# Score tiles of two heads, and a projection with masked weights and its bias on TensorE

### What does this kernel compute?

```python
y = _dcnv3_core(xp, offset, mask)        # 16 groups, 9 taps, bilinear, masked
return y @ w_out + b_out                 # then: x + gamma1 * _ln(y, ln1_g, ln1_b)
...
a, v = _attn_scores(xw, qkv_w, qkv_b)    # windows of 64 tokens, 8 heads of 32 channels
a = jax.nn.softmax(a + bias[None], axis=-1)
out = jnp.einsum('bhnm,bhmd->bhnd', a, v)
xf = jnp.fft.rfft(xw, axis=-2, norm='ortho')
xf = jnp.concatenate([xf.real, xf.imag], axis=-2)     # 66 spectral tokens
af, vf = _attn_scores(xf, qkv_w, qkv_b)
af = jax.nn.softmax(af, axis=-1)
outf = jnp.einsum('bhnm,bhmd->bhnd', af, vf)
# ... inverse transform, out + xr, projection, residual, MLP
```

### What was edited?

In the sampling ScalarE copies both halves as they are. TensorE projects both, with two copies of the projection's weights that hold zeros where the other half counts, after a product of one row of ones and the bias. ScalarE copies the result out of PSUM and adds the epsilon to the variance, both of which VectorE did. In the spectral stage a score product takes two heads over 64 rows. ScalarE writes a key copy for each of the two over all 128 rows, with a scale and a bias that are zero for the other head's rows. The spatial scores then lie in parts of three banks, and VectorE adds their position bias in three instructions. Hunks that follow from these are left out.

```diff
-        bo_bc = sb("bo", [PIX, C])
+        wo_half = sb("wo_half", [P, 2, KC, C])
+        ones = sb("ones", [1, PIX])
+        bo_sb = sb("bo", [1, C])
+        eps = sb("eps", [PIX, 1])
...
-        yT = sb("yT", [P, 2, PIX, KC])
+        yT = sb("yT", [P, 2, 2, PIX, KC])
...
+            for t in range(2):
+                v.tensor_scalar(wo_half[:, t].rearrange("p k n -> p (k n)"), wo_sb[:].rearrange("p k n -> p (k n)"), sides[:, t:t + 1],
+                                None, ALU.mult).then_inc(halved, 1)
...
-            def join(g, q):
-                v.wait_ge(y_halved, g + 1)
-                v.scalar_tensor_tensor(out=turned(q), in0=half_of(q, 1), scalar=sides[:, 1:2], in1=turned(q), op0=ALU.mult,
-                                       op1=ALU.add).then_inc(y_taken, 1)
-
-            def take(g, q):
-                v.wait_ge(o_made, g + 1)
-                v.tensor_tensor(tok[:, q % 4], o_ps[0:PIX, q % 2, 0:C], bo_bc[:], ALU.add).then_inc(o_taken, 1)
-
             def measure(g, q):
-                v.wait_ge(o_taken, g + 1)
+                v.wait_ge(copied, g + 1)
                 v.bn_stats(stats[:, q % 2], tok[:, q % 4]).then_inc(statted, 1)
...
-            def guard(g, q):
-                v.wait_ge(aggred, g + 1)
...
-                    do(join, -1)
...
-                    do(take, -2)
                     tap(5)
                     do(measure, -2)
                     tap(6)
                     do(gather_up, -2)
                     tap(7)
-                    do(guard, -2)
...
+            def copy_out(g, q):
+                act.wait_ge(o_made, g + 1)
+
+                wait(act, scaled, g - 3)
+                wait(act, added, g - 3)
+                act.activation(tok[:, q % 4], o_ps[0:PIX, q % 2, 0:C], ACT.Copy).then_inc(copied, 1)
+
+            def guard(g, q):
+                act.wait_ge(aggred, g + 1)
+                act.activation(mv[:, q % 2, 1:2], mv[:, q % 2, 1:2], ACT.Identity, bias=eps[:]).then_inc(var_ready, 1)
...
-                act.activation(turned(q), half_of(q, 0), ACT.Identity, scale=sides[:, 0:1]).then_inc(y_halved, 1)
+                act.activation(yT[:, q % 2].rearrange("p t (b y) c -> p b t (y c)", b=2),
+                               y_ps[:, q % 2, :, 0:2 * KC * SIDE].rearrange("p b (t e) -> p b t e", t=2), ACT.Copy).then_inc(y_taken, 1)
...
-                    for step, d in ((exp, 3), (weigh, 3), (load_om, 5), (take, 0), (evict, 2)):
+                    for step, d in ((exp, 3), (weigh, 3), (load_om, 5), (copy_out, -2), (take, 0), (guard, -3), (evict, 2)):
...
-                wait(pe, o_taken, g - 1)
+                wait(pe, copied, g - 1)
+                to = o_ps[0:PIX, q % 2, 0:C]
+                pe.matmul(to, ones[:], bo_sb[:], start=True, stop=False)
                 for c in range(KC):
-                    ins = pe.matmul(o_ps[0:PIX, q % 2, 0:C], yT[:, q % 2, :, c], wo_sb[:, c], start=(c == 0), stop=(c == KC - 1))
+                    for t in range(2):
+                        ins = pe.matmul(to, yT[:, q % 2, t, :, c], wo_half[:, t, c], start=False, stop=(c == KC - 1 and t == 1))
                 ins.then_inc(o_made, 1)
...
-        kB = sb("kB", [P, 2, KC, QH, ALL])
+        kB = sb("kB", [P, 2, KC, 2, ALL])
+        two_sb = sb("two", [P, 2])
+        bk_sb = sb("bk", [P, KC, 2])
...
+        def space_of(t, c):
+
+            if t == 0:
+                return s_ps[:, c * 2 * WTOK:(c + 1) * 2 * WTOK]
+            return f_ps[:, 1 - c, 4 * FT:4 * FT + 2 * WTOK]
+
+        def turned_head(h):
+
+            c, t, u = h // QH, h // 2 % 2, h % 2
+            return t * QH + c * 2 + u
...
-            pool.memset(kB[:], 0.0).then_inc(zeroed, 1)
             pool.memset(half[:], -0.5).then_inc(zeroed, 1)
-            pool.wait_ge(zeroed, 2)
+            pool.wait_ge(zeroed, 1)
...
+            for c in range(KC):
+                v.tensor_scalar(bk_sb[:, c], two_sb[:], bq_sb[:, 2 + c:3 + c], None, ALU.mult).then_inc(made, 1)
...
                     wait(v, p_made, (n - 1) * 4 + 2)
-                    v.tensor_tensor(a.rearrange("p h m -> p (h m)"), s_ps[:], rel[:].rearrange("p h m -> p (h m)"),
-                                    ALU.add).then_inc(soft, 1)
+                    flat, lean = [b.rearrange("p (c t u) m -> p c t (u m)", c=KC, t=2) for b in (a, rel[:])]
+                    v.tensor_tensor(flat[:, :, 0], s_ps[:, 0:KC * 2 * WTOK].rearrange("p (c e) -> p c e", c=KC), lean[:, :, 0], ALU.add)
+                    for c in range(KC):
+                        ins = v.tensor_tensor(flat[:, c, 1], space_of(1, c), lean[:, c, 1], ALU.add)
+                    ins.then_inc(soft, 1)
...
-                    for h in range(QH):
-                        a, b = h * HD, h * HD + HD
-                        ins = act.activation(kB[a:b, k, c, h], src[a:b], ACT.Identity, bias=bq_sb[a:b, j:j + 1])
+                    for u in range(2):
+                        ins = act.activation(kB[:, k, c, u], src, ACT.Identity, bias=bk_sb[:, c, u:u + 1], scale=two_sb[:, u:u + 1])
                     ins.then_inc(g_taken, 1)
...
                     pe.wait_ge(g_taken, n * G + QKV + 4)
                     wait(pe, soft, soft_at(n - 1, SPACE, 1))
+                    wait(pe, soft, soft_at(n - 1, 2, 2))
                     hold(pe, pe_passed)
-                    for w in range(2):
-                        for c in range(KC):
-                            a = w * WTOK
-                            ins = pe.matmul(s_ps[a:a + WTOK, c * QH * WTOK:(c + 1) * QH * WTOK], qT[:, k, c, a:a + WTOK],
-                                            kB[:, k, c, :, a:a + WTOK], start=True, stop=True)
+                    for c in range(KC):
+                        for w in range(2):
+                            for t in range(2):
+                                a, rows = w * WTOK, slice(t * P // 2, (t + 1) * P // 2)
+                                ins = pe.matmul(space_of(t, c)[a:a + WTOK], qT[rows, k, c, a:a + WTOK],
+                                                kB[rows, k, c, :, a:a + WTOK], start=True, stop=True, skip_group_check=True)
                 else:
 
-                    wait(pe, soft, soft_at(n, 1, 2) if job == 2 else soft_at(n - 1, 2, 2))
+                    wait(pe, soft, soft_at(n, 1, 2) if job == 2 else soft_at(n, SPACE, 1))
+                    hold(pe, pe_passed)
                     for c in range(KC):
-                        a = P + (job - 1) * FT
-                        ins = pe.matmul(f_ps[0:FT, c, 0:QH * FT], qT[:, k, c, a:a + FT], kB[:, k, c, :, a:a + FT],
-                                        start=True, stop=True)
+                        for t in range(2):
+                            a, rows = P + (job - 1) * FT, slice(t * P // 2, (t + 1) * P // 2)
+                            ins = pe.matmul(f_ps[0:FT, t, c * 2 * FT:(c + 1) * 2 * FT], qT[rows, k, c, a:a + FT],
+                                            kB[rows, k, c, :, a:a + FT], start=True, stop=True, skip_group_check=True)
                 ins.then_inc(scored, 1)
...
-                    ins = pe.matmul(p_ps[0:FT, w, h * WTOK:(h + 1) * WTOK], sf[:, w, h], idft_sb[:], start=True, stop=True)
+                    ins = pe.matmul(p_ps[0:FT, w, h * WTOK:(h + 1) * WTOK], sf[:, w, turned_head(h)], idft_sb[:], start=True, stop=True)
...
+    given["twos"] = np.tile(np.repeat(np.eye(2, dtype=np.float32), P // 4, axis=0), (2, 1))
```

More of the change, by code:

```diff
@@ L7 @@
 from contextlib import ExitStack
+import itertools
 import numpy as np
@@ L652, in dcn_sample @@
         approved = sem("approved")
-        y_halved = sem("y_halved")
+        copied = sem("copied")
+        halved = sem("halved")
         y_taken = sem("y_taken")
         o_made = sem("o_made")
-        o_taken = sem("o_taken")
         statted = sem("statted")
@@ L671, in dcn_sample @@
         cells = wt_ps[0:PIX].rearrange("p (x e) -> p x e", e=P)[:, 0:SPAN, 0:ROW]
[L673 to L679, removed]
         def patch(k):
@@ L770, in body @@
                         fold_back(*ahead)
-            for dst, src in ((id_sb[:], ident), (wo_sb[:], w_out.rearrange("(k p) n -> p k n", p=P)), (bo_bc[:], row_bc(b_out, PIX)),
+            for dst, src in ((id_sb[:], ident), (wo_sb[:], w_out.rearrange("(k p) n -> p k n", p=P)), (bo_sb[:], row_bc(b_out, 1)),
                              (gain_bc[:], row_bc(gain, PIX)), (bias_bc[:], row_bc(bias, PIX)), (fac_bc[:], row_bc(factor, PIX)),
@@ L797, in _ @@
             pool.memset(nil[:], 0.0).then_inc(consts, 1)
-            pool.wait_ge(consts, SH + 5)
+            pool.memset(ones[:], 1.0).then_inc(consts, 1)
+            pool.memset(eps[:], EPS).then_inc(consts, 1)
+            pool.wait_ge(consts, SH + 7)
             pool.wait_ge(tested, 4)
@@ L908, in general @@
                 with nc.allow_non_contiguous_dma(reason="a far column is turned"):
-                    for c in range(KC):
+                    for c, t in itertools.product(range(KC), range(2)):
                         for p0 in range(0, P, PIECE):
```

(59 more changed lines are left out.)

### Where does the old version spend its time?

How to read it: one execution, slowest core, us unless ns; L and a number is a source line. 1 busy time by engine, 2 the same in 40 slices (tenths; PEclk the granted TensorE clock), 3 DMA queues, 4 the chain that set the end, 5 groups by cost and what they waited for, 6 DMA issues and landing times. The chain is left out here.

```text
span 7184.6 us, 179864 instructions
## 1 busy us (share of the span) xinstructions
PE 5386.7 (75%) x66770; PEld 4302.2 (60%) x66770; DVE 4728.8 (66%) x9867; ACT 3114.1 (43%) x6093; POOL 2087.3 (29%) x1846
## 2 busy tenths in 40 slices
PE   5774666555667577777699965748888888887999
PEld 3442544444445344444499954537777777776999
DVE  4775999999967555555466622227666766665666
ACT  2333545444522355555322211216666666663222
POOL 2454888788843100010011100001111111111111
PEclk7886878788889899999899978879999999998999
DMA  3222566566533100000111125340000000001111
GB/s 95 89 84 82 162 166 165 161 165 168 163 112 92 45 23 22 25 25 22 35 41 41 44 45 106 57 105 16 15 15 15 15 15 15 15 15 39 41 41 39
DMA packets 417071, 473.30 MB, mean 66 GB/s; under 512 B 234356, under 2 KB 371737, under 8 KB 406187
## 3 DMA queue, kind: packets, MB, share of 16 engines
q1 hardware_dynamic: 382955, 429.08, 22.6%
q10 hardware_dynamic: 33536, 36.98, 1.8%
HBM read 297.07 MB, written 181.69 MB: 67 GB/s over the span
## 5 line engine op out<-in xcount | busy, mean ns | idle before, releaser
L811 POOL TENSOR_TENSOR sa_part<-sa_hat,sa_hatm 112x400 f32<-112x400 f32 x1008 | 1073.7, 1103 | 249.2 <-DVE sa_hatm L973 249.2
L1190 PE MATMUL sa_y_ps<-sa_band,sa_v 64*32 64x112 f32 x25088 | 670.5, 370 | 589.3 <-DMA sa_band<-sheets 486.1
L1190 PEld LDWEIGHTS sa_y_ps<-sa_band,sa_v 64*32 64x32 f32 x25088 | 563.8, 128 | 691.8 <-issue 679.6
L1579 ACT ACTIVATE m_hT<-m_hp,m_b 128x448 f32<-128x448 f32 x504 | 320.8, 636 | 748.1 <-PE m_hp L102 538.6
L984 DVE TENSOR_TENSOR sa_wt_ps<-sa_wt_ps,sa_part 112x400 f32<-112x400 f32 x1008 | 580.4, 576 | 33.0 <-ACT sa_wt_ps L1115 5.6
L100 PE MATMUL m_yp<-m_w_high,m_h_high 128*112 128x256 f32 x1792 | 505.8, 282 | 0.0
L101 PE MATMUL m_yp<-m_w_low,m_h_high 128*112 128x256 f32 x1792 | 501.8, 280 | 0.0
L102 PE MATMUL m_yp<-m_w_high,m_h_low 128*112 128x256 f32 x1792 | 501.7, 280 | 0.0
L100 PE MATMUL sp_g_ps<-sp_x_high,sp_wq_high 128*128 128x260 f32 x1176 | 403.2, 343 | 123.4 <-ACT sp_kB L2967 107.6
L2810 POOL TENSOR_TENSOR sp_rstd<-sp_mv,sp_half 128x1 f32<-128x1 f32 x98 | 54.0, 551 | 1291.1 <-DVE sp_mv L2860 1291.1
L2967 ACT ACTIVATE sp_kB<-sp_g_ps,sp_bq 32x260 f32<-32x260 f32 x784 | 367.2, 468 | 31.9 <-PE sp_g_ps L102 24.4
(11 more groups left out here) (249 smaller groups left out, 14235.4 us busy)
## 6 DMA issues: line engine op xcount, KB each, us to landing
sa_band<-sheets SPq DMA_DIRECT2D x448, 154.0 KB, 3.1
sheets<-sa_wt SPq DMA_DIRECT2D x224, 171.5 KB
sa_band<-sheets SPq DMA_DIRECT2D x224, 112.0 KB, 3.0
m_xt<-one SPq DMA_DIRECT2D x56, 448.0 KB
two<-m_yo SPq DMA_DIRECT2D x56, 448.0 KB
sa_band<-sheets SPq DMA_DIRECT2D x224, 98.0 KB, 3.1
om<-fr_oms SPq DMA_DIRECT2D x14, 1512.0 KB, 6.9
sa_om<-om ACTq DMA_DIRECT2D x107, 189.0 KB, 3.2
```

Of the source, the lines that this page charges most:

```text
L811: pool.tensor_tensor(part[:, two, k].rearrange("p s (t g) -> p s t g", g=GROUPS), gx.to_broadcast(shape), gy.to_broadcast(shape), ALU.mult ...
L1190: ins = pe.matmul(to[:, c], v_sb[rows, (q + dx) % RING, group * GC:(group + 2) * GC], band[rows, q % 2, :, at:at + 2].rearrange("p y g -> ...
L1579: nc.scalar.activation(hT[:, c], hp[:, (k * HC + c) % 4, 0:MT], ACT.Gelu, bias=b1_sb[:, c:c + 1]).then_inc(h_ready, 1)
```

### How long did it take before?

| what | value |
|---|---|
| measured time, median of 3 | 7187.24 us |
| profiled execution | 7186.21 us, span 7184.6 us |
| mean granted TensorE clock | 0.887 of full speed |
| TensorE matmuls / weight loads busy | 5386.7 us (75%) / 4302.2 us (60%) |
| VectorE / ScalarE / GpSimd busy | 4728.8 (66%) / 3114.1 (43%) / 2087.3 us (29%) |
| GpSimd's tap products in the sampling | 1008 of 1103 ns, 249.2 us idle for VectorE's masked hats |
| the key copies of the spectral stage | run from 4812.1 to 6499.4 us |
| the copies of a sampled column | run from 704.9 to 2057.8 us |

### Faster or slower?

New time over old: 0.974, so faster.

The changed kernel takes 6997.23 us (median of 4 runs, 6987.19 to 7011.22) against 7184.59 us in the same comparison: a ratio of 0.974, 95% interval 0.9722 to 0.9758, 187 us less. The profiled execution took 7011.22 us, the slowest of the four. The forecast was 7007 us, with 45 us less in the sampling and 135 us less in the spectral stage. The stages moved otherwise.

A forecast was written before the change was run, and what follows sets the result against it. VectorE was taken to pace the sampling, with a two-column loop close behind; in the spectral stage key copies held up TensorE. 7187 less 45 (sampling) and 135 (spectral) gave 7007 us, range 6905 to 7095.

The forecast's parts named there:

- The keys' term: Spectral stage: four full key copies for eight quarter ones end TensorE's idle time for keys, 1.07 us a pair.
- The tiles' term: Spectral stage: score tiles of 64 rows may run two at once, counted as 0.4 us a pair.
- VectorE's add in three pieces: Spectral stage: adding the spatial scores' position bias in three instructions costs 0.1 us a pair.
- the moved guard: Sampling: adding the epsilon on ScalarE instead of VectorE costs ScalarE, with its longer copy, 0.4 us a column.
- VectorE would lose 0.9 us a column: Sampling: without join, bias add and guard, pace-setting VectorE's column shortens by some 0.9 us, overlap included.
- The two-column loop: Sampling: eviction, sheets through DRAM, TensorE's column and copy form a near second limit, leaving 0.4 us gain per column.
- the longer projection: Sampling, inside the loop over two columns: growing from 4 to 10 TensorE records takes about 1.8 us more.
- The slack: Sampling: ScalarE's 3.0 us idle per column before eviction counted as the loop's slack, 0.8 us left after the change.

### Why was the prediction right in its time and wrong in its parts?

**The main cause of the 187 us.** ScalarE's key copies. A pair of windows needed eight quarter copies of 470 ns, and now four full ones of 562 ns: 2.25 us in place of 3.76 us, where half was forecast. The changed kernel with the score products put back to 128 rows, so with the new keys alone (its scores mix heads: a measure and not a kernel to be had), had a spectral stage of 1522.9 us against 1687.3 us before: 164 us of the 213 us that the stage gained. The score tiles of 64 rows added 48 us on top. In the other order the keys count for more still: with the tiles alone the stage took 1708.9 us, and the new keys took 234 us off that.

**The keys' term: right cause, too small, and the clock left out.** The term was 1.07 us a pair, the time that one TensorE product waited for a key. The new keys alone gave 1.68 us (164.4 over 98). At a granted clock of 1.00 a pair took 16.97 us before and 15.69 us with the new keys, 1.28 us less. Almost all of the rest is TensorE's clock, which the sum put at nothing: before, nine of 97 pairs took 18.4 to 21.4 us at a clock of 0.69 to 0.77, some 37 us more in all than at 16.97 us; with the new keys no pair took more than 15.70 us. In one pair of each kernel the inverse transform starts 3.31 us after the first key copy, and the product behind it 5.55 us after that copy before and 4.29 us with the new keys: the gain lies where TensorE waited for a key.

**The tiles' term: right in the instruction, counted low on the path.** Two tiles at once were expected to save 0.4 us on the spatial scores and as much on a set of spectral ones, of which a pair has two; the sum took 0.4 us for all, less 0.1 us for VectorE's add in three pieces. The products did save 0.43 us and 0.38 us each; the three pieces took 0.82 us from start to end in place of 0.69 us; 0.3 us a pair was forecast and 0.5 us came (15.69 to 15.19 us). Here the spatial products went from 1.09 us to 0.66 us. The Trainium skill, in "TensorEngine Tiling (Array Packing)", section "Key Properties", says that different tiles can load weights and multiply in parallel; the trace agrees. On their own the tiles were no gain: with the old keys the stage took 1708.9 us, 21.6 us more than before. Where the clock stayed at 1.00 they did save, 16.35 us a pair against 16.97 us; but in 48 of 97 pairs the granted clock fell, to a mean of 0.81 to 0.90, and these took 17.9 to 19.4 us.

**The sampling: wrong side.** The forecast was 45 us less; the span grew from 1352.9 to 1383.4 us, and the kernel with the old sampling was 31 us faster than the whole change. The step that failed is the one that charged the moved guard (the epsilon added to the variance) with its own short time on ScalarE, 0.4 us with the longer copy. What counted was its place: it stands behind a copy that waits for TensorE and behind two loads that ScalarE issues after it, and GpSimd's power, which stands ahead of the next tap products, waits for it. That wait went from 30.5 us to 220.7 us. With it the forecast that VectorE would lose 0.9 us a column failed: the delayed tap products ran beside VectorE's masked hats, these took 1590 ns (median) in place of 899 ns, and VectorE, with three steps fewer, was busy for 1242.6 us of the span against 1250.1 us before. With the guard moved to the start of ScalarE's column alone, the wait was 44.0 us, VectorE was busy for 1136.9 us, the span was 1347.0 us and the kernel took 6971.41 us. That move takes the guard ahead of the copy and of the loads, so it does not tell the two apart; nor did a run change the hats alone.

**The two-column loop: seen, but with too much slack.** The forecast saw that the longer projection stands inside the loop of eviction, sheets, column and copy, took the 3.0 us that ScalarE idles before an eviction as slack, and left 0.4 us of gain per column. With the guard early the gain was 0.05 us a column (1352.9 to 1347.0 us over 111 intervals), and VectorE waited 107.3 us for cells that ScalarE clears behind the eviction. The slack was the mis-sized term: ScalarE issues the loads in that time, and with the guard early 75 of 112 evictions started with no other wait, after 1.3 us of idle time each. By these rows, as an estimate, 3.0 us less 1.3 us for the loads, 1.3 us for the longer projection (2.6 us against 1.27 us, where 1.8 us was forecast) and 0.4 us for ScalarE's longer steps leaves nothing; no run moved the loads. With the guard early and the projection cut to four records as well, the span fell to 1271.9 us and the kernel took 6889.04 us, a gain of 0.73 us a column; VectorE was busy for 0.90 us a column less than before, what it was forecast to lose. Cutting the projection alone gave 1346.5 us. So both limits had to go, and the change left both in place. The kernel of 6889 us leaves out the bias and half of the channels' products, so it shows the limit and is not a kernel to be had.

**The total** came within 10 us of the forecast since 78 us too little in one stage met 75 us too much in the other. Of the 78 us, some 21 us are the keys, 20 us the tiles and 37 us the clock. That the two misses cancelled was luck.

### What carries over to other kernels?

When a small step moves to another engine, price the place and not the duration: find what stands ahead of it in that engine's order, loads that it issues included, what that waits for, and who waits for the step. Where two limits stand close, an edit that lifts one shows nothing, so test them together before calling either harmless. And look at single rounds of a loop and not only at their mean: here nine slow pairs of 97 hid a gain of 37 us that no wait in the profile names, and a change that shortens the products looked like a loss only by the pairs in which the clock fell.

### What was not expected of the hardware?

TensorE's clock fell without any long wait: with score tiles beside the old keys it was busy for 1.30 and 1.29 us of two successive 2 us windows, its longest single wait in them 1.0 us, and its clock then stood at 0.50 while it was busy without a pause, so that sixteen records took 2.07 us in place of 1.17 us. These busy times do not tell when the clock falls: the kernel before was busy for 1.27 and 1.29 us of two successive windows in the same place of a pair (5214 to 5218 us), and its clock stayed at 1.00. That kernel had nine slow pairs of 97, the one with the tiles and the old keys 48. Why one pair loses the clock and the next does not is open.

VectorE's masked hats took 899 ns each (median) before, when GpSimd waited for them, and 1590 ns after, when GpSimd's products ran beside them; those went from 1051 to 1111 ns (medians). With the guard early, and GpSimd waiting for the hats again, they took 901 ns (mean of 46). The Trainium skill's page "SBUF — State Buffer", section "Who interferes with whom", says that a VectorE instruction with two inputs in SBUF contends with a GpSimd instruction that reads SBUF; these three runs agree.
